# Count building with 16 tile numbers per load on VectorE, 20 table values per load on TensorE, and PSUM banks numbered through all rows

## The diff under test

The tables for TensorE shrink from 16 to 10 entries per eight pairs, so that one load takes two of them (20 values) for the whole loop iteration. VectorE loads 16 tile numbers per iteration in place of twice 8. A bank's PSUM address is now 13 times the row plus the bank, modulo 8, so that the numbering runs on from row to row; `s_free` starts at 8 in place of 5, and ScalarE's copies and clears follow the new numbering.

```diff
--- before.py
+++ after.py
@@ -588,7 +588,7 @@
                 dve.wait_ge(s_place2, NG)
 
 
-PE_ROW = 16
+PE_ROW = 10
 I16 = mybir.dt.uint16
 
 
@@ -786,12 +786,12 @@
                 step(v.tensor_scalar(packed[:, 0, :], packed[:, 0, :], float(NT - 1), None, ALU.min))
                 step(v.tensor_scalar(packed[:, 3, :], jj[:, :], float(4 * P), None, ALU.mult))
                 step(v.tensor_scalar(jm[:, :], jj[:, :], float(JB - 1), None, ALU.min))
+                step(v.scalar_tensor_tensor(jm[:, :], got[:, :, 2 * JB:LOAD].rearrange("p b o -> p (b o)"), float(JB),
+                                            jm[:, :], ALU.mult, ALU.add))
                 step(v.tensor_copy(j_i[:, :], jm[:, :]))
                 step(v.tensor_scalar(j_i[:, :], j_i[:, :], 7, 9, ALU.bitwise_and, ALU.logical_shift_left))
                 step(v.tensor_copy(packed[:, 1, :], j_i[:, :]))
-                step(v.tensor_scalar(jm[:, :], jm[:, :], 1.0, None, ALU.add))
-                step(v.scalar_tensor_tensor(packed[:, 2, :], got[:, :, 2 * JB:LOAD].rearrange("p b o -> p (b o)"), float(JB),
-                                            jm[:, :], ALU.mult, ALU.add))
+                step(v.tensor_scalar(packed[:, 2, :], jm[:, :], 1.0, None, ALU.add))
                 dve.sem_inc(s_tab, 1)
                 dve.wait_ge(s_mat, 5)
                 step(v.tensor_copy(turned[0:KB, :], ps[0:KB, 0:P]))
@@ -906,22 +906,22 @@
                 with pe.Fori(0, NCH // HOTS) as i:
                     for v in range(HOTS):
                         c = i * HOTS + v
-                        if v % 2 == 0:
+                        if v == 0:
                             at = values(nc, mybir.EngineType.PE,
-                                        tabs[0:1, bass.ds(i * (HOTS // 2 * PE_ROW) + v // 2 * PE_ROW, LOADS + 2)], 7 * BANK)
-                        wait_alone(pe, s_free, at[LOADS + v % 2], passed_pe)
+                                        tabs[0:1, bass.ds(i * (HOTS // 2 * PE_ROW), PE_ROW + LOADS + 2)], 7 * BANK)
+                        wait_alone(pe, s_free, at[v // 2 * PE_ROW + LOADS + v % 2], passed_pe)
                         wait_alone(pe, s_hot, c + 1, passed_pe)
                         for u in range(CHUNK):
-                            mm = nc.tensor.matmul(acc[:, bass.ds(at[v % 2 * CHUNK + u], BANK)], at_src[:, v, u, :],
+                            mm = nc.tensor.matmul(acc[:, bass.ds(at[v // 2 * PE_ROW + v % 2 * CHUNK + u], BANK)], at_src[:, v, u, :],
                                                   at_dst[:, v, u, :], start=False, stop=True, skip_group_check=True)
                         mm.then_inc(s_pair, 1)
-                pe.wait_ge(s_free, NB * JB + 5)
+                pe.wait_ge(s_free, NB * JB + 8)
                 pe.wait_ge(s_over1, 1)
                 nc.tensor.matmul(acc[0:1, 0:1], over1[:, :], ones1[:, :], start=True, stop=True).then_inc(s_overp, 1)
 
             @block.scalar
             def _(act):
-                act.sem_inc(s_free, 5)
+                act.sem_inc(s_free, 8)
 
                 def save_strips(i, s0, half, n):
 
@@ -929,13 +929,14 @@
                     act.dma_start(strips8.rearrange("j p c -> p j c")[:, :, bass.ds(s0 * P, n * P)],
                                   narrow[:, half, :, 0:n * P].bitcast(U8)).then_inc(s_strips[half], 16)
 
-                def bank(b):
-                    return acc[:, (b % 8) * BANK:(b % 8) * BANK + width(b)]
-
-                def clear(n, b):
+                def bank(row, b):
+                    at = (row * JB + b) % 8 * BANK
+                    return acc[:, at:at + width(b)]
+
+                def clear(n, row, b):
 
                     act.wait_ge(s_evac, n)
-                    nc.scalar.activation(bank(b), none[:, 0:width(b)], ACT.Copy).then_inc(s_free, 1)
+                    nc.scalar.activation(bank(row, b), none[:, 0:width(b)], ACT.Copy).then_inc(s_free, 1)
 
                 def body(i, s, half, r, sends):
                     at = values(nc, mybir.EngineType.Activation, tabs[64:65, bass.ds(s * H16, JB)], NCH + HOTS)
@@ -946,13 +947,13 @@
                             if b == lo:
                                 wait_alone(act, s_kept[q], s * 16 + 16, passed_act)
                         w = width(b)
-                        nc.scalar.activation(wide[:, b * BANK:b * BANK + w], bank(b), ACT.Copy,
+                        nc.scalar.activation(wide[:, b * BANK:b * BANK + w], bank(half * ROWS + r, b), ACT.Copy,
                                              accum_out=part[:, bass.ds(s, 1), b:b + 1].rearrange("p o b -> p (o b)")
                                              ).then_inc(s_evac, 1)
                         if b > 0:
-                            clear(s * JB + b, b - 1)
+                            clear(s * JB + b, half * ROWS + r, b - 1)
                         elif not isinstance(s, int) or s > 0:
-                            clear(s * JB, JB - 1)
+                            clear(s * JB, half * ROWS + r - 1, JB - 1)
                         for q, (lo, hi) in enumerate(QUARTERS):
                             if b == hi - 1:
                                 act.wait_ge(s_evac, s * JB + b + 1)
@@ -966,7 +967,7 @@
                 act.sem_inc(s_cast, JB)
                 act.wait_ge(s_none, 1)
                 rows_of(act, body)
-                clear(NB * JB, JB - 1)
+                clear(NB * JB, 0, JB - 1)
                 save_strips(None, NB - 1, 0, 1)
                 for q in range(len(QUARTERS)):
                     act.wait_ge(s_kept[q], 16 * (NB + 1))
@@ -1010,11 +1011,11 @@
                 def chunks(i):
                     for v in range(HOTS):
                         c = i * HOTS + v
-                        if v % 2 == 0:
-                            tile = values(nc, mybir.EngineType.DVE, tabs[32:33, bass.ds(c * CHUNK, LOADS)], NT - 1)
+                        if v == 0:
+                            tile = values(nc, mybir.EngineType.DVE, tabs[32:33, bass.ds(c * CHUNK, HOTS * CHUNK)], NT - 1)
                         wait_alone(dve, s_pair, c + 1, passed_dve)
                         for u in range(CHUNK):
-                            of = ends[:, bass.ds(tile[v % 2 * CHUNK + u], 1), :].rearrange("p o f -> p (o f)")
+                            of = ends[:, bass.ds(tile[v * CHUNK + u], 1), :].rearrange("p o f -> p (o f)")
                             nc.vector.tensor_scalar(at_src[:, v, u, :], lanes[:, 0:P], of[:, 1:2], None, ALU.is_equal)
                             mark = nc.vector.tensor_scalar(at_dst[:, v, u, :], lanes[:, :],
                                                            doff[:, bass.ds(c * CHUNK + u, 1)], of[:, 0:1],
```

## The computation

```python
def lhat(v):                                  # layer 0, 15 times
    return segment_sum(w[:, None] * v[src], dst, num_segments=N) + diag_w * v
...
msg = features[src] * ci[src][:, None]        # layer 3
agg = segment_sum(msg, dst, num_segments=N) * cj[:, None]
```

## The kernel as it stood

| what | value |
|---|---|
| time, median of 3 | 11523.45 us (11522.8 to 11529.24) |
| profiled execution | 11519.9 us, span 11518.1 us |
| first and last start of `at_src` on VectorE | 2569.9 and 4241.0 us |
| 200 us of that stage (3400 to 3600), busy | VectorE 159.90, TensorE 112.59, ScalarE 86.34, GpSimd 50.96 us |
| the same, granted clock of TensorE | 0.63 of full speed |
| the same, share of the DMA engines | 0.41 |

### Profiler output for the unedited kernel

The page is one execution under the profiler, slowest core; times in us unless marked ns, Lnnn a source line. Parts: engine busy times, 40 slices in busy tenths (PEclk is TensorE's granted clock), DMA queues, the critical chain, the costliest instruction groups (busy, mean ns, idle before and its releaser), DMA issues. The chain is left out here.

```text
span 11518.1 us, 243360 instructions
## 1 busy us (share of the span) xinstructions
PE 8430.3 (73%) x66830; PEld 6947.6 (60%) x66831; DVE 5654.7 (49%) x21570; ACT 2455.6 (21%) x7474; POOL 6861.9 (60%) x7283
## 2 busy tenths in 40 slices
PE   5888888875555559999999879999997533333336
PEld 4666666631111129999999868888885433333336
DVE  8444444427787862222222256666665233443342
ACT  1333333324444420000000022222221000000000
POOL 2777777712222237777776467777773377777750
PEclk9999999996666669999999955555555555555557
DMA  4111111124444348888888622222222111111123
GB/s 166 32 32 32 32 32 32 32 91 149 145 150 150 122 141 271 269 268 265 266 267 267 210 52 51 51 51 51 51 51 36 34 21 21 21 21 21 21 44 113
DMA packets 839154, 1189.23 MB, mean 103 GB/s; under 512 B 448557, under 2 KB 664510, under 8 KB 831886
## 3 DMA queue, kind: packets, MB, share of 16 engines
q1 hardware_dynamic: 289330, 786.78, 21.6%
q0 software_dynamic: 211744, 150.26, 7.4%
q10 hardware_dynamic: 337854, 249.12, 7.2%
HBM read 878.67 MB, written 306.90 MB: 103 GB/s over the span
## 5 line engine op out<-in xcount | busy, mean ns | idle before, releaser
L1183 PE MATMUL acc<-parts,cbuf 128*128 128x144 bf16 x36015 | 2263.7, 227 | 60.9 <-DMA cbuf<-strips 37.3
L1183 PEld LDWEIGHTS acc<-parts,cbuf 128*128 128x128 fp8e4 x36015 | 2262.6, 98 | 62.0 <-issue 62.0
L300 POOL DMA_INDIRECT sorted<-record_s,row_s x1616 | 1638.1, 1014 | 704.6 <-issue 701.9
L2251 POOL DMA_INDIRECT sorted<-record2c,row2c x1616 | 1571.2, 972 | 667.3 <-issue 524.3
L1410 POOL DMA_INDIRECT got<-r_table,ring x1668 | 1586.9, 951 | 511.9 <-issue 474.3
L1410 POOL DMA_INDIRECT got<-u_table,ring x1668 | 1581.4, 948 | 514.7 <-issue 390.0
L1786 PE MATMUL sum<-got,onehot 128*128 128x48 f32 x3336 | 800.8, 415 | 1316.7 <-issue 964.9
L1786 PEld LDWEIGHTS sum<-got,onehot 128*128 128x128 f32 x3336 | 742.8, 328 | 1374.7 <-issue 1009.0
L915 PE MATMUL acc_b<-at_dst,at_src 128*128 128x512 bf16 x2272 | 903.6, 558 | 774.7 <-DVE at_dst L1019 358.5
L992 POOL CAST narrow_b<-wide_b 128x512 fp8e4<-128x512 f32 (+1 forms) x637 | 416.2, 655 | 1266.8 <-ACT wide_b L949 1264.6
L915 PEld LDWEIGHTS acc_b<-at_dst,at_src 128*128 128x128 bf16 x2272 | 281.7, 124 | 1397.0 <-issue 1367.9
(11 more groups left out here) (319 smaller groups left out, 12735.4 us busy)
## 6 DMA issues: line engine op xcount, KB each, us to landing
cbuf<-strips SPq DMA_DIRECT2D x784, 784.0 KB
counts<-wide_b ACTq DMA_DIRECT2D x98, 768.0 KB, 3.3
counts<-wide_b ACTq DMA_DIRECT2D x49, 1024.0 KB
strips<-narrow_b ACTq DMA_DIRECT2D x12, 3136.0 KB, 14.3
sorted<-fill_s SPq DMA_DIRECT2D x53, 688.0 KB
rec_b<-sorted SPq DMA_DIRECT2D x106, 344.0 KB
rec<-sorted SPq DMA_DIRECT2D x421, 86.0 KB
record_s<-in_attr ACTq DMA_DIRECT2D x404, 80.0 KB
```

Source lines behind the costliest of these rows:

```text
L300: pool.indirect_dma_start(out=sorted1, out_offset=bass.IndirectOffsetOnAxis(ap=row[:, u, j:j + 1].bitcast(U32), axis=0), in_=record[:, u, ...
L1183: mm = nc.tensor.matmul(of_strip(p, u, 0, W3), cbuf[:, u, s * P:(s + 1) * P], parts[:, slot, s, :], start=(s == 0), stop=(s == NB - 1))
L2251: pool.indirect_dma_start(out=self.out, out_offset=bass.IndirectOffsetOnAxis(ap=self.row[:, b, t:t + 1].bitcast(U32), axis=0), in_=self.re ...
```

## On the chip

About level: a run takes 0.33% less time than it did.

| kernel | median us | ratio to before, 95% interval |
|---|---|---|
| before | 11522.8 (7 runs) | |
| with the change | 11482.88 (11477.69 to 11489.01, 7 runs) | 0.9967 [0.9955, 0.9978] |

The change makes the kernel 40 us faster, a third of the 128 us that were forecast, and the time lies above the range given. The profiled execution has a span of 11475.9 us. Its gain lies in the count stage: the `at_src` instructions there run from 2571.7 to 4197.6 us, 1625.9 us against 1671.1 us before.

What follows compares the result with a forecast made beforehand. The prediction took VectorE to bound the count stage: 11523 us less 25 us for the larger load and 105 us for fewer waits gives 11393, stated as 11395 us, 8 times in 10 between 11320 and 11475 us.

Steps and rivals of the forecast that it cites:

- VectorE bounds the stage, and only its idle time can pay: Count stage: VectorE bounds some 1674 us; only shortening its 355.0 us idle pays; TensorE, ScalarE and GpSimd have room.
- 200 us of the idle time are waits for TensorE to release a hot buffer: VectorE, count stage: of 355 us idle, 155 us are register loads, the other 200 us waits for TensorE's hot buffers.
- 142 times a least load gap: VectorE's register loads in the count stage: 142 times about 1.1 us, estimated at 155 us of its idle time.
- the 105 us of the sum: Count stage: the gain claimed from half to two thirds of VectorE's 200 us of waits going away.
- Eight banks in place of five win back 105 us: TensorE's PSUM banks: five hide about 10 us of a ScalarE stop, three more hide 8 us; 105 us gained.
- ScalarE's stops of up to 15.3 us come from the DMAs that drain its buffer: ScalarE, count stage: stands 219.4 us in 42 stretches waiting for draining DMAs; TensorE then waits 185.8 us for cleared banks.
- The larger load wins 25 us on VectorE: VectorE's register load: removing the middle gap saves 50 us, perhaps half given back at the iteration's top; 25 us won.
- The strongest way to end slower: Loads cost by value, drain VectorE and TensorE, stops outlast eight banks: 0.3 us more per iteration, about 11565 us; slower 0.05.

## Looking back

### Why the prediction was right in its direction and wrong in its size

The measured outcome, 40 us faster, has this main cause: VectorE now stops for a register load once per loop iteration and not twice, and each stop that is gone saves a restart. Its idle time outside loads and waits is 72 us in every kernel with two loads per iteration and 43 us in every kernel with one; with a restart's effect on the overlap of its compares this makes some 40 us. The much larger gain that was forecast did not come, because the idle time was not made of the waits it was laid to. The stage is paced by register loads, whose time goes by the value: VectorE's idle time inside its loads stayed as it was (269.7 us before, 275.8 us after), and four unneeded values in each load cost 131 us. The deeper lead (TensorE may be eight banks ahead of ScalarE's clears in place of five) removed no wait that mattered by itself: with the new banks and lead alone the kernel took 11523.63 us, ratio 0.9999. The lead is needed all the same: with the long loads and a lead of five the same restarts are saved, but the kernel took 11647.55 us.

VectorE in the count stage of all eight kernels, summed from the instruction records of one profiled run each (us; these runs lie up to 9 us below the median of their kernel). "Loads" and "hot buffers" are idle time within register loads and before a hot buffer was seen free, "rest" is all other idle time.

| kernel | VectorE's loads per iteration | stage | busy | loads | hot buffers | rest |
|---|---|---|---|---|---|---|
| before | 2 | 1671.4 | 1318.9 | 269.7 | 10.9 | 71.9 |
| new banks and lead alone | 2 | 1665.1 | 1321.6 | 260.0 | 11.1 | 72.4 |
| new banks and lead, TensorE's long load | 2 | 1644.0 | 1313.1 | 241.8 | 16.6 | 72.4 |
| new banks and lead, VectorE's long load | 1 | 1635.0 | 1312.7 | 273.1 | 6.7 | 42.5 |
| the whole change | 1 | 1626.1 | 1294.9 | 275.8 | 12.9 | 42.5 |
| the whole change, four values more per load | 1 | 1755.8 | 1271.3 | 431.6 | 10.4 | 42.5 |
| long loads, old banks, lead of five | 1 | 1787.2 | 1316.3 | 319.0 | 108.5 | 43.4 |
| the whole change with a lead of five | 1 | 1790.8 | 1315.2 | 321.5 | 110.9 | 43.2 |

- **VectorE bounds the stage, and only its idle time can pay.** Nearly right. Busy time and idle time in its loads make up 1589 us of 1671 us before and 1571 of 1626 us after. But TensorE, said to have room, is close behind: its busy time and its idle time in loads came to 1400 us before and 1531 us after, 94% of the stage. The step had counted its matmuls and not the 2.4 us load before every eight of them.
- **200 us of the idle time are waits for TensorE to release a hot buffer.** This is the step that failed. The gap between 355 us of idle time and 142 times a least load gap was called a wait for TensorE. It fed the 105 us of the sum. In the kernel before, 269.7 us of VectorE's idle time lie within its own loads, and 10.9 us in the time up to the release of a hot buffer. The least gap was a bad measure of a load: its length was 1823 ns at least but 2152 ns in the median and up to 7849 ns. On average 1.6 of its 2.6 us were hidden behind queued instructions before, and 2.4 of 4.4 us after.
- **Eight banks in place of five win back 105 us.** Wrong; alone they won 0. The 185.8 us that the view of waits laid on ScalarE's clears were largely TensorE's loads: over the whole stage the view lays 221.6 us on clears, and 141 us of them lie inside register loads of TensorE. Time up to the release of a cleared bank was 43.8 us of TensorE's idle time, and time in loads 495.1 us.
- **ScalarE's stops of up to 15.3 us come from the DMAs that drain its buffer.** Wrong as well. ScalarE too has a load in every row, and of its idle time 257.9 us before lie in those loads: 36 of about 3.7 us, and 12 that began or ran just after the write of four strips was issued, most of them about 11.5 us. Of the 240 us that ScalarE stood before its copies without a named releaser, over the whole stage, 191 us lie in these loads and 2 us before the semaphores of the DMAs that drain its buffer. The longest stop, 15.3 us, is a load of 8.4 us after 5.2 us between the loop's branch and the next instruction.
- **The larger load wins 25 us on VectorE.** By size about right, but under a condition that the prediction did not see. Beside the new banks VectorE's long load wins 26 us alone (11499.64 us), and TensorE's, which was to hide, wins 24 us (11501.88 us). With VectorE's load it is not load time that is saved but the restart around a load: 71.9 to 42.5 us, while its idle time in loads stayed (273.1 us). TensorE's long load didn't hide: its idle time in loads grew from 495 to 726 us when it alone was long. It still won, and the records show the gain as less idle time of VectorE within its own loads, 241.8 us in place of 269.7 us; why is not shown.
- **The strongest way to end slower**, that loading costs by the value and the long load drains both engines, named a real mechanism, though the whole change did not end slower. With the long loads and the old lead of five the kernel did take 11643.38 us. TensorE then runs bursts of 16 pairs, about four and a half banks (637 banks for 2272 pairs), and with five banks of lead its sequencer is held before the last chunk of the burst, so the next load starts late and hides less behind queued matmuls: of a load 0.8 us were hidden with a lead of five (951 us of loads, 842 us of idle time in 141 of them) and 1.7 us with eight (964 and 725 us). VectorE's wait for hot buffers rose to 108.5 us. TensorE's sequencer stood before clears that had not come for 261 us in all with the lead of five and for 0.3 us with eight. The forecast took this for a small chance because it took eight banks to be worth 105 us with or without long loads. In truth they are worth 0 us with short loads and 160 us with long ones.

So the two halves of the change can't be added up: long loads cost 117 us without the lead, win 40 us with it, and the lead is what turns the one into the other. That the lead is what does it, and not the numbering, is shown by the kernel with the whole change and a lead of five: 11647.55 us.

Of the 45 us that the stage lost, 29 us are the idle part of the restarts, and VectorE's busy time fell by 24 us, against 6 us more in loads and 2 us more before hot buffers. The records split the 24 us too. Neighbouring compares overlap, so that an `at_dst` compare costs 0.32 us from its start to the next start, but the last one before a stop costs its full 0.40 us. There were 171 such stops before and 39 after, which makes 10 to 12 us. About 8 us come from fewer slow compares beside a cast of GpSimd (see the last section), and 4 us from shorter copies of new edge ends. So some 40 us go with the restarts.

What stays open is which of the two engines sets the pace, as the run with four more values lengthened the loads of both, and why TensorE's long load alone shortened VectorE's idle time in loads, a gain that the whole change does not have.

### What to carry to other kernels

Read the sequencer's rows before putting an "issue" gap down to something else: here a register load of 8 to 24 values from SBUF cost 0.22 to 0.24 us per value at the least, and joining two of VectorE's saved only the restart around each. A load of 4 values took 0.34 us elsewhere in the kernel, so shorter loads would be worth a trial. Where an attribution of waits names the engine whose semaphore came last, see what the waiting engine's own sequencer was doing in the gap; here nearly two thirds of TensorE's "waits for ScalarE" were register loads. And a change that makes work come in bursts may need its buffers deepened in the same step: tried one at a time, the new banks would have won nothing and the long loads would have lost 117 us.

### What the runs showed of the hardware that was not expected

- **Register loads beside a large DMA write are long.** In the kernel after, from 3600 to 3640 us, one write of four strips was issued at 3621.46 us. The loads in that window:

```profile
L838 DVEq TENSOR_LOAD <-tabs x3: 3584/3584/12215, 3602.3 to 3623.3; - x3
L838 PEldq TENSOR_LOAD <-tabs x3: 6032/6857/10643, 3605.7 to 3626.7; - x3
...
L838 ACTq TENSOR_LOAD <-tabs x1: 8262/8262/8262, 3627.4 to 3627.4; - x1
```

  VectorE's load that began at 3623.3 us took 12.2 us, ScalarE's took 8.3 us, and ScalarE's timeline shows such a stop as the forecast had taken for a wait for its buffer:

```profile
3621.46 0.39 ACTq L929 DMA_DIRECT2D strips<-narrow_b  x1
3636.13 0.60 ACT L950 ACTIVATE wide_b<-acc_b 128x512 f32<-128x512 f32 x1 [15.23 <-issue]
```

  All 12 loads of VectorE over 7.5 us in this kernel, and all 12 of ScalarE, overlap the time from 1 us before to 14 us after the issue of such a write, which took about 15 us to land. Before the change the loads of VectorE in these stretches add up to 130 us and after it to 136 us, so this bears little on the difference. No run left the write out, so that the write is the cause is not shown.
- **The kernels with bursts had a higher granted clock.** From 3400 to 3600 us TensorE was granted 0.63 of full speed before and 0.71 after (a mean of its two levels, 1.2 and 2.4 GHz); over the whole stage its matmuls were busy 805.4 us in place of 903.6 us, and yet little came of it. The kernel with the long loads alone was granted 0.69 in the same stretch and was slower than the kernel before. The kernel after, then that one:

```profile
3400.00:3600.00 200.00, 103.12 (x284) 36.54 (x282) 161.28 (x577) 89.38 (x243) 52.52 (x82) 0.71 0.41 145
```

```profile
3400.00:3600.00 200.00, 89.48 (x245) 31.49 (x244) 140.37 (x499) 77.10 (x210) 44.09 (x70) 0.69 0.42 142
```

  The columns are the stretch, its length, the busy time (and instructions) of TensorE, its weight loads, VectorE, ScalarE and GpSimd, then the granted clock, the DMA share and GB/s. With VectorE's long load and the new banks the whole stage had 0.65, as against 0.66 before, and the kernel was still 26 us faster, so these 26 us do not come from the clock.
- **20 values at once are slower than twice 10.** TensorE's load of 20 values takes 4718 ns at the least but 6328 ns in the median, where two loads of 10 take 4784 ns (twice 2392 ns). Loads of the other engines overlap it most of the time but are not the reason: 32 of these loads lie far from the strip writes and beside no other engine's load, and their median is 6.28 us. The reason stays open.
- **A compare of VectorE beside a cast of GpSimd takes longer.** In the kernel before, an `at_src` compare takes 0.25 us and an `at_dst` compare 0.40 us on average, but 335 of the first and 180 of the second took 0.60 and 0.72 us, and each of these 515 overlaps a cast of GpSimd. Not every compare beside a cast is slow. In the kernel after there are 474 slow ones, and 77 us of casts fall into VectorE's idle time in place of 54 us.
